# Twelve turned states, and an own order of work, in the last of sixteen items of a state-space scan

## The edit

Only the last item is changed. Four more of its states (4, 5, 9, 12) are turned: ScalarE multiplies and TensorE transposes, where GpSimd multiplied. Of its C products VectorE keeps two (states 5 and 15), and GpSimd has fourteen. The conversion of the convolution's weights to fp32 moves from GpSimd to ScalarE, after its last product. VectorE gates the item before (post) after scan 5 and not after scan 4, has two of the statistics behind states 13 and 14, two behind the last C product and two behind the last gate (before: six behind states 8 to 13), and adds the early output pieces behind states 9 and 12 (before: 7 and 10). ScalarE and TensorE have lists of their own for this item. The diff, cut to its core:

```diff
 AT_KERNELS = (8, 9, 10)
-LAST_POOL = tuple(s for s in DVE_C if 8 <= s <= 12)
-AT_STATS = 8
+LAST_DVE = (5, 15)
+LAST_POST = 5
+LAST_TURNED = tuple(sorted(TURNED + (4, 5, 9, 12)))
+LAST_DECAYS = {1: (2, 3), 2: (4, 5), 3: (6,), 4: (7,), 6: (8, 9), 7: (10,), 9: (11, 12), 10: (13,), 12: (14,), 13: (15,)}
+LAST_PRODUCTS = {0: (5,), 1: (6,), 3: (7,), 4: (9,), 5: (10,), 7: (12,), 8: (13,), 10: (14,), 12: (15,)}
+AT_STATS = 13
 WARM_UP = 14
 KEEP_WARM = 13
-AT_EXACT = (11, 12)
 AT_EARLY_OUT = (5, 6, 8, 9)
-AT_EARLY_ADD = (7, 10)
+AT_EARLY_ADD = (9, 12)
...
+def ahead(n):
+    return LAST - NST + LAST_TURNED[2] if n == LAST - NST + TURNED[2] else n
+def is_turned(n):
+    return n % NST in (TURNED if n < LAST - NST else LAST_TURNED)
+def before_turned(n):
+    m = min(n, LAST - NST)
+    return before(TURNED, m) + sum(s < n - m for s in LAST_TURNED)
+def before_plain(n):
+    return n - before_turned(n)
 def by_pool(n):
-    return n % NST in POOL_C and n != LAST - 1 or n - LAST + NST in LAST_POOL
-def given_away(n):
-    return sum(LAST - NST + s < n for s in LAST_POOL) - (n == LAST and NST - 1 in POOL_C)
+    return n % NST in POOL_C if n < LAST - NST else n % NST not in LAST_DVE
 def pool_outputs(n):
-    return before(POOL_C, n) + given_away(n)
+    m = min(n, LAST - NST)
+    return before(POOL_C, m) + sum(s not in LAST_DVE for s in range(n - m))
 def dve_outputs(n):
-    return before(DVE_C, n) - given_away(n)
+    return n - pool_outputs(n)
...
             def times_b(n):
-                if n >= LAST:
+                if n >= LAST or is_turned(n):
                     return
                 k, s = n // NST, n % NST
...
                     wait(pool, xc_ready, 2 * k + 2)
                     wait(pool, u_tok_mm, 2 * k)
-                    wait(pool, plain_input, before(PLAIN, NST * k))
+                    wait(pool, plain_input, before_plain(NST * k))
                     if k > 0:
                         pool.tensor_tensor(u[:, :, :], dt[m][:, :, :], xc[m][:, :, :], ALU.mult).then_inc(u_ready, 1)
...
                                 FAR).then_inc(dt_far, 1)
-            def exact_weights(n):
-                pool.wait_ge(k_copied, 4)
-                wait(pool, plain_input, before(PLAIN, LAST))
-                pool.tensor_copy(k_exact[n], k_t[n][:, :, :]).then_inc(k_exact_ready, 1)
             def pads():
-                wait(pool, plain_input, before(PLAIN, LAST))
+                wait(pool, plain_input, before_plain(LAST))
                 for s in range(COVERED):
                     wait_output(pool, LAST - NST + s)
...
                             times_b(NST * k + b)
                     prepare(k + 1, s)
-                    if k == ITEMS - 1 and s in AT_EXACT:
-                        exact_weights(AT_EXACT.index(s))
             pads()
...
                 for s in range(NST):
                     n = NST * k + s
+                    if k == ITEMS - 1:
+                        for e in LAST_DECAYS.get(s, ()):
+                            decays(NST * k + e)
+                        for e in LAST_PRODUCTS.get(s, ()):
+                            products(NST * k + e)
+                        continue
                     for e in ACT_EARLY.get(s, ()):
                         if NST * k + e >= 0:
...
                     for e in ACT_PRODUCTS.get(s, ()):
                         if NST * k + e >= 0:
-                            products(NST * k + e)
+                            products(ahead(NST * k + e))
                     if k == 0:
                         kernels(s)
+            wait(act, plain_input, before_plain(LAST))
+            for n in range(2):
+                copy(k_exact[n], k_t[n][:, :, :]).then_inc(k_exact_ready, 1)
             for layer in range(2):
...
                     if k >= 0:
                         scan(n)
-                    if k > 0 and s == DVE_POST and POST_INSIDE:
+                    if k > 0 and s == (LAST_POST if k == ITEMS - 1 else DVE_POST) and POST_INSIDE:
                         post(k - 1)
                     if k >= 0:
...
                     if k == ITEMS - 1 and s in AT_EARLY_ADD:
                         add_last(AT_EARLY_ADD.index(s), 0)
-                    if k == ITEMS - 1 and 0 <= s - AT_STATS < TILES - 2:
+                    if k == ITEMS - 1 and 0 <= s - AT_STATS < 2:
                         statistics(0, s - AT_STATS)
+            statistics(0, 2)
+            statistics(0, 3)
             post(ITEMS - 1)
+            statistics(0, 4)
+            statistics(0, 5)
             for part in range(2):
                 add_last(part, 1)
...
                         pe.wait_ge(*copied(NG - 2))
                         pe.wait_ge(*copied(NG - 1))
-                    for e in PE_TURNS.get(s, ()):
-                        if NST * k + e >= 0:
-                            turn_input(NST * k + e)
+                    if k == ITEMS - 1:
+                        if s + 2 in LAST_TURNED:
+                            turn_input(NST * k + s + 2)
+                    else:
+                        for e in PE_TURNS.get(s, ()):
+                            if NST * k + e >= 0:
+                                turn_input(NST * k + e)
                     prepare(k + 1, s)
                     for e in PE_SUMS.get(s, ()):
                         sum_states(NST * k + e)
```

More of the change, by code:

```diff
@@ L520, in spread_b @@
                 if k > 0:
-                    sp.wait_ge(plain_input, before(PLAIN, NST * (k - 1) + states[-1] + 1))
+                    sp.wait_ge(plain_input, before_plain(NST * (k - 1) + states[-1] + 1))
                 spread(b_wide, PLAIN.index(states[0]), k, states[0], len(states), b_loaded[q])
@@ L683, in plain_decays @@
             def plain_decays(n):
-                if n >= LAST or n % NST in TURNED:
+                if n >= LAST or is_turned(n):
                     return
@@ L703, in turned_decays, with decays @@
                                    scale=a_neg[k % 2][:, h, s:s + 1]).then_inc(turned_decay, 1)
+            def decays(n):
+                if is_turned(n):
+                    turned_decays(n)
+                else:
+                    plain_decays(n)
             def products(n):
@@ L709, in products @@
                 k, s = n // NST, n % NST
-                j = before(TURNED, n)
+                j = before_turned(n)
                 wait(act, u_tok_ready, 2 * k + 2)
@@ L881, in scan @@
                 s = n % NST
-                if s in TURNED:
-                    wait(dve, turned_decay, HALVES * before(TURNED, n + 1))
-                    wait(dve, turned_input, before(TURNED, n + 1))
+                if is_turned(n):
+                    wait(dve, turned_decay, HALVES * before_turned(n + 1))
+                    wait(dve, turned_input, before_turned(n + 1))
                     decay, source = tile(n), pair[n % PAIRS]
                 else:
-                    wait(dve, plain_input, before(PLAIN, n + 1))
-                    wait(dve, plain_decay, HALVES * before(PLAIN, n + 1))
+                    wait(dve, plain_input, before_plain(n + 1))
+                    wait(dve, plain_decay, HALVES * before_plain(n + 1))
                     decay, source = pair[n % PAIRS], tile(n)
```

## The computation

```python
def _mamba(x, ...):                       # B sequences of L=32, 128 -> 256 channels, 16 states
    ...
    dt = softplus(dbc[..., :RANK] @ W_dt.T + b_dt)
    A = -exp(A_log)
    def step(h, inp):
        dt_t, B_t, C_t, x_t = inp
        dA = exp(dt_t[:, :, None] * A)
        h = dA * h + (dt_t * x_t)[:, :, None] * B_t[:, None, :]
        return (h, einsum('bdn,bn->bd', h, C_t))
    ...
    y = y + xc * D_skip
    return einsum('ble,de->bld', y * silu(z), W_out)

x = y1 + y2 + x                           # both Mambas, then the convolutions:
out = relu(batch_norm(x, gamma0, beta0))  # statistics over the whole batch
out = conv3x3(out, E0 * sign(w0))
out = relu(batch_norm(out, gamma1, beta1))
return conv3x3(out, E1 * sign(w1)) + x
```

## The kernel as it stood

| what | value |
|---|---|
| median of three runs | 846.07 us |
| the profiled execution: time, span | 846.57 us, 844.8 us |
| busy over the span: TensorE, VectorE, ScalarE, GpSimd | 91%, 89%, 86%, 84% |
| one scan on VectorE | 2.27 to 2.28 us |
| scans of the last item: first starts, last ends | 710.35 us, 758.38 us |
| first convolution starts | 770.10 us |

### Its profile

How to read it: one execution, slowest core, us unless ns; L and a number is a source line. 1 busy time by engine, 2 the same in 40 slices (tenths; PEclk the granted TensorE clock), 3 DMA queues, 4 the chain that set the end, 5 groups by cost and what they waited for, 6 DMA issues and landing times.

```text
span 844.8 us, 13105 instructions
## 1 busy us (share of the span) xinstructions
PE 766.3 (91%) x4510; PEld 380.9 (45%) x4510; DVE 750.1 (89%) x482; ACT 725.1 (86%) x1301; POOL 713.0 (84%) x337
## 2 busy tenths in 40 slices
PE   8688989998999999999999999999999897778998
PEld 4534334333434343444344434444444443437876
DVE  2798999999999999999999999999999999995241
ACT  4789999999999999999999999999999999555050
POOL 0658999999999999999999999999999999990000
PEclk9699989999999999999999999999999999999999
DMA  7807061444425252717071716362434535100001
GB/s 202 299 4 272 28 238 65 161 167 134 169 87 216 73 206 66 237 58 270 27 252 49 251 52 225 103 203 100 164 139 119 185 86 205 38 1 1 1 37 63
DMA packets 39146, 110.97 MB, mean 131 GB/s; under 512 B 7244, under 2 KB 9384, under 8 KB 39080
## 3 DMA queue, kind: packets, MB, share of 16 engines
q1 hardware_dynamic: 37724, 109.84, 37.7%
q10 hardware_dynamic: 1356, 0.29, 0.2%
HBM read 106.97 MB, written 3.15 MB: 130 GB/s over the span
## 4 chain that ended last, share of the span: by engine, by line
DVE 45%; issue 22%; ACT 14%; PE 13%; POOL 4%; SPq 2%; DMA 1%; DVEq 0%; ACTq 0%; POOLq 0%
DVE state L891 21%; DVE bank L891 19%; PE bank L1302 8%; ACT product L715 4%; ACT bank L691 3%; ACT state L702 3%; POOL state L595 3%; DVE state L901 2%; PE bank L1094 1%; PE bank L1087 1%; SPq L403 1%; ACT L750 1%; ACT dt L755 1%; POOL state L586 1%; DVE x_tok L913 1%
## 5 line engine op out<-in xcount | busy, mean ns | idle before, releaser
L595 POOL TENSOR_TENSOR state<-state,wide 128x1024 f32<-128x1024 f32 x161 | 377.8, 2365 | 9.1 <-DVE state L891 9.1
L586 POOL TENSOR_TENSOR state<-u,wide 128x1024 f32<-128x1024 f32 x128 | 301.4, 2367 | 10.5 <-PE bank L1094 10.5
L1094 PE MATMUL bank<-state,ident 64*64 64x512 f32 x2048 | 270.8, 640 | 4.4 <-POOL state L595 4.4
L891 DVE TENSOR_TENSOR_SCAN state<-state,bank 128x1024 f32<-128x1024 f32 x95 | 214.6, 2270 | 2.9 <-PE bank L1087 2.9
L715 ACT ACTIVATE product<-u_tok,b_tok 128x256 f32<-128x256 f32 x512 | 212.3, 496 | 1.4 <-PE bank L1087 0.9
L1087 PE MATMUL bank<-ident,product 128*128 128x128 f32 x1024 | 140.0, 281 | 57.8 <-ACT product L715 22.8
L691 ACT ACTIVATE bank<-dt,a_neg 128x512 f32<-128x512 f32 x256 | 165.4, 677 | 28.7 <-DVE state L891 17.3
L1087 PEld LDWEIGHTS bank<-ident,product 128*128 128x128 f32 x1024 | 112.5, 143 | 153.8 <-issue 97.3
L702 ACT ACTIVATE state<-dt,a_neg 128x512 f32<-128x512 f32 x256 | 166.6, 711 | 0.8 <-PE bank L1094 0.8
L891 DVE TENSOR_TENSOR_SCAN state<-bank,state 128x1024 f32<-128x1024 f32 x66 | 149.8, 2270 | 0.8 <-ACT bank L691 0.8
L891 DVE TENSOR_TENSOR_SCAN bank<-bank,state 128x1024 f32<-128x1024 f32 x62 | 141.5, 2283 | 3.7 <-ACT bank L691 2.8
(11 more groups left out here) (102 smaller groups left out, 504.6 us busy)
## 6 DMA issues: line engine op xcount, KB each, us to landing
wide<-bc_rows SPq DMA_DIRECT2D x176, 512.0 KB, 6.1
wide<-bc_rows SPq DMA_DIRECT2D x32, 256.0 KB, 3.6
x_t<-in_x_dram SPq DMA_DIRECT2D x4, 512.0 KB, 4.8
out_dram<-x_t SPq DMA_DIRECT2D x8, 256.0 KB, 2.0
k_room<-in_L_conv_w_dram SPq DMA_DIRECT2D x2, 576.0 KB, 4.8
bc_rows<-dbc SPq DMA_DIRECT2D x16, 64.0 KB, 1.6
state<-in_L_conv_W_in_dram SPq DMA_DIRECT2D x2, 256.0 KB, 3.8
x_tok<-in_x_dram ACTq DMA_DIRECT2D x1, 256.0 KB, 3.6
```

What stands on the lines that cost most here:

```text
L586: pool.tensor_tensor(tile(n), u[:, :, :], over_halves(b_wide[:, PLAIN.index(s), :]), ALU.mult).then_inc(plain_input, 1)
L595: pool.tensor_tensor(tile(n), tile(n), over_halves(c_wide[:, n % NST, :]), ALU.mult).then_inc(output_pool, 1)
L891: dve.tensor_tensor_scan(flat(target), flat(decay), flat(source), 0.0, ALU.mult, ALU.add).then_inc(scanned, 1)
L1094: return pe.matmul(y_sum[64 * h:64 * h + 64, b, :], weights[rows, :], source[rows, h, :], start=first, stop=last)
```

## Forecast, written ahead of the run

GpSimd and VectorE together were taken to bound the last item; savings of 4.8 and 6.4 us, less about 1 and 2 us of waits, bring the last gate 3 to 3.5 us earlier: 846.07 - 3.3, about 842.8 us, range 840.3 to 846.0.

## On the chip

Faster: a run takes 0.71% less time than it did.

The changed kernel takes 840.51 us (median of five runs, 839.39 to 841.76), 5.56 us less than before. Run against run, the ratio is 0.9929 with a 95% interval of 0.9909 to 0.9948, which is 4.4 to 7.7 us of 846.07. (The ratios here go run against run, so they are not exactly those of the medians.)

The account below looks back on a forecast made before the run.

Parts of the forecast that it names:

- both engines bound the last item: Last item: GpSimd and VectorE bound the kernel together, GpSimd with 0.9 us idle up to the last gate; ScalarE has room.
- GpSimd would lose 4.8 us: Last item, GpSimd: four inputs and two conversions fewer, three C products more; net one product (2.39 us) and 2.4 us less.
- The 49.7 us: GpSimd from 710.3 us to the last gate, before: thirteen C products, seven plain inputs and two weight conversions.
- VectorE would lose 6.4 us: Last item, VectorE: loses three C products of 1.22 us and four statistics of 0.68 us.
- they fill time in which VectorE waited before: Behind the last state: statistics move into VectorE's waits for TensorE, two of them beside the last sum.
- the product for state 5 ahead of the decay of state 2 costs about 1 us: Last item: the product for state 5 now precedes the decay of state 2, costing about 1 us of the gain.
- scans would wait for TensorE, together about 2 us: Last item: four more turned inputs in TensorE's program order and a later gate holding its first sum delay scans, about 2 us.
- the strongest way to the other side: In-order TensorE waits for GpSimd's C products ahead of scans' transposes: four 2.39 us waits less 4.8, about 851 us; slower: 0.10.
- within half a per cent: Whole kernel: time within 0.5% of before, chance 0.58; against 0.32 for faster by over 0.5% and 0.10 for slower.

## Review

### Why the prediction was right on both engines and wrong on the waits for TensorE

**The main cause.** The last item was bound by VectorE and GpSimd together, each nearly full from the item's first scan to the last gate, and the change lightens both at once. From the first scan of the last item to the last gate the kernel before takes 50.57 us and the changed kernel 45.20 us in an undisturbed execution: 5.37 us less, against a timed difference of 5.56 us (4.4 to 7.7 by the interval of the ratio). (An undisturbed execution is the profiled one of a second run of the changed kernel, unedited, called the repeat here; the first trace of the changed kernel has 46.74 us, for a reason told below.) Neither half does it. With VectorE's share alone undone (three more C products and all six statistics back on its path) the stretch was 50.26 us although GpSimd then idled for 12.8 us; with GpSimd's share alone undone (four inputs and two weight conversions back on it, beside the three C products that the change gives it) the kernel took 851.55 us, slower than before, with VectorE waiting 7.2 us at the gate for TensorE's sums of GpSimd's late products.

**That both engines bound the last item: right.** For VectorE the first of the two runs just named shows it. For GpSimd the trace before does: up to its last C product it had 0.94 us of idle time in 48.27 us, so a lighter VectorE by itself had next to nothing to gain. The second run shows how much it loses when it hands C products to a GpSimd that is not relieved.

**That GpSimd would lose 4.8 us: a little too small.** The 49.7 us that the prediction counted from 710.3 us on take in whole an input that had begun before:

```profile
709.09 2.38 POOL L586 TENSOR_TENSOR state<-u,wide 128x1024 f32<-128x1024 f32 x1
```

From the first scan of the last item to the end of its last C product GpSimd worked 47.3 us before and 41.9 us in the repeat (43.13 us with 1.20 of them idle), 5.4 us less. The gate followed that product by 2.30 us before and by 2.07 us in the repeat.

**That VectorE would lose 6.4 us: right.** Its last C product before was this one:

```profile
758.49 1.23 DVE L901 TENSOR_TENSOR state<-bank,wide 128x1024 f32<-128x1024 f32 x1
```

From its first scan of the last item to the end of that product, VectorE took 49.37 us with 1.25 us of waits before, and 43.59 us with 1.78 us of waits in the repeat: 48.1 and 41.8 us of work, 6.3 us less. Each C product is worth a little more than its own 1.22 us: put back on VectorE, the one of state 13 set its two neighbouring scans 1.35 us further apart, and three of that make 4.1 us (the three put back alone lengthened the stretch by only 3.14 us, because 0.9 us of waits went, ahead of scan 5 and at the gate). Each of four statistics sets the scans around it 0.6 us apart, 2.4 us in all. Two of these four now stand between the last C product and the gate, and there they fill time in which VectorE waited before, as the prediction said: behind them the gate still waits 0.42 us for TensorE's sums of GpSimd's last product. With all six statistics put back behind states 8 to 13 the stretch was 1.51 us longer than in the repeat.

**That the product for state 5 ahead of the decay of state 2 costs about 1 us: right.** Scan 2 waited 0.97 us for that decay in the first trace and 0.98 in the repeat, and with the decay put first the stretch was 1.06 us shorter.

**That scans would wait for TensorE, together about 2 us: this is the step that failed.** In the repeat scans did wait 0.8 us for TensorE (0.52 and 0.28). What the prediction left out is that the kernel before already waited for TensorE: 1.1 us at the early additions of output pieces and 0.2 us at a scan, and none of this is left after. The early additions now stand behind later states, which is the likely reason: in the run with VectorE's share undone, where VectorE had the 48.1 us of work of the kernel before but the additions kept their later places, they waited for nothing. No run puts them back alone. The time from the last C product to the gate grew from 1.20 to 1.61 us. TensorE's share of the sum is therefore 0.8 - 1.25 + 0.4, about 0, and not +2: the sum is -6.3 + 1.0 + 0 = about -5.4 us, where the prediction had -6.4 + 1 + 2 = -3.4. (That the measured terms add up is no proof of its own, since VectorE's time is its work and its waits.) The first trace after did show 2 us of waits behind TensorE, and would have been read as the prediction coming true: 1.5 us behind sixteen matmuls of the output projection of the item before, and 0.5 us behind the turn that followed them. The repeat had the same matmuls in 2.15 us instead of 3.26 and no wait behind them; the 0.5 us stayed. Those 1.5 us are the difference between 46.74 and 45.20 us.

**That TensorE, in order, would wait for GpSimd's C products ahead of the transposes and make the kernel slower (851 us), the strongest way to the other side: it did not come.** In the repeat TensorE's matmuls wait for GpSimd's products only once, 1.19 us, ahead of the very last sums, where no transpose is left to be held up.

**The forecast as a whole** was 842.8 us with "within half a per cent" as the likeliest case; 840.51 us lies 0.7% below the time before. The gain of the last item alone, 5.37 us, is 0.63% of 846.07, over that line.

**What stays open.** In the one trace of the kernel before, the last item begins 0.8 to 1.8 us later than in six of the seven traces after, whose work up to there is the same but for one product, and 2.3 us later than in the seventh, that of the run with GpSimd's share undone, whose work up to there is the same altogether. For the changed kernel and its repeat one step of 1.24 us arises between 121 and 133 us (smaller shifts elsewhere make up the rest), where the granted clock from 120 to 130 us was 0.66 before and 0.83 in both traces after; the run with the C products put back alone, at 0.67 there, gained only 0.13 us in that place. That points to the clock of single executions and not to the change, but one trace of the kernel before can't settle it. Its last item is not free of low clock either: 0.75 was granted from 709 to 714 us and 0.72 from 723 to 728, and VectorE's waits for TensorE soon behind these stretches were 0.2 us each, so an estimate of what this added to the 50.57 us is 0.4 us at most. Between the 5.37 us of the last item and the 6.0 us of the ratio nothing more is claimed.

### What to carry to other kernels

When two engines are both full in a stretch, price the change on both, and prove it by undoing each half: here a load moved from one to the other, or one engine lightened alone, gave next to nothing or cost time. When an order is changed, the waits that it ends belong into the sum as well as those it brings; here the two cancelled. And before one wait of 1 to 2 us is taken for an effect of the change, look at a second execution.

### What the runs showed of the hardware

TensorE's granted clock can fall in one execution and not in another at the same place of the same program. From 714 to 718 us TensorE was busy for 1.80 us of 4.00 in the first trace of the changed kernel and for 1.65 us of 4.00 in the second, at 1.00 in both; from 718 to 723 us it was granted 0.66 in the first and 1.00 in the second. Sixteen 128x128 matmuls of the output projection in that stretch of the first trace took from 281 to 579 ns each: 281 ns is what they take at the level of 2.4 GHz, and the longest, about twice that, belongs to the level of 1.2 GHz. The Trainium skill, "TensorE: Matmul & The Clock Gate", section "What's actually happening", says of the rise at a kernel's start that the gate's window runs freely and does not start anew with the kernel, so that the place of the transition varies. The two traces show such a difference between executions for a fall in the middle of a kernel; the window itself no trace here shows.

The windows of engine busy time in the first trace (window, us; then busy us and instructions of each engine, granted clock, DMA share, GB/s):

```profile
714.00:718.00 4.00, 1.80 (x16) 1.60 (x16) 3.23 (x2) 4.00 (x9) 4.00 (x3) 1.00 0.71 217
718.00:723.00 5.00, 5.00 (x30) 3.60 (x29) 3.48 (x3) 5.00 (x11) 5.00 (x3) 0.66 0.11 41
```

and in the second:

```profile
714.00:718.00 4.00, 1.65 (x14) 1.47 (x15) 3.02 (x2) 4.00 (x9) 4.00 (x3) 1.00 0.58 194
718.00:723.00 5.00, 5.00 (x45) 3.45 (x43) 4.48 (x4) 5.00 (x11) 5.00 (x3) 1.00 0.15 60
```

GpSimd's products are not slowed by VectorE's scans beside them: seven in a row took 16.27 to 16.30 us, 2.33 us each, beside scans of 2.26 to 2.29 us, and three in a row took 6.98 us, also 2.33 us each, in the run with GpSimd's share undone, where VectorE stood still during most of them. The Trainium skill, "SBUF — State Buffer", section "Who interferes with whom", has it that a VectorE instruction with at most one input in SBUF (outside the two-port modes) does not contend with GpSimd; the scans and C products here read one input from PSUM, and the trace agrees.
